# Attention scores from three bf16 parts, the mask on VectorE, and GpSimd taking all low parts of the probabilities, in a macaron block

## What was changed

Query and key are split into three bf16 parts instead of two fp32r parts, with six products of parts stacked as 96 contraction rows, three rows of bias, and three for the negated maximum (in the transposed scores). The two heads of a pair lie behind each other in the free dimension instead of in different partitions. The mask matmuls of `scores` are gone and VectorE adds the mask in PSUM ahead of the maxima; `scores_t` keeps its mask matmuls. The third part of query and key takes one more ScalarE copy and one more VectorE subtraction. All low parts of the probabilities are on GpSimd. On VectorE the scaling of a context quarter, the layer-norm statistics and the normalisations stand in other places of the order.

```diff
-        mx = sb("mx", [P, 2, 2, 2, HALF], F32)
-        NM = sb("NM", [P, 2, 2, 2, 2, HALF], F32)
+        mx = sb("mx", [P, 2, 2, HALF, 2], F32)
+        mr = sb("mr", [P, 2, HALF, 2], F32)
+        NM = sb("NM", [P, 2, 2, 3, HALF, 2], BF16)
...
-        HL = sb("HL", [P, 2, 2, S], F32R)
+        HL = sb("HL", [P, 3, 2, S], BF16)
...
-        QS, e = place("QS", [P, 2, PAIRS, S], F32R, region)
-        KS, end = place("KS", [P, 2, PAIRS, S], F32R, e)
+        QS, e = place("QS", [P, 2, PAIRS, 2, S], BF16, region)
+        KS, end = place("KS", [P, 2, PAIRS, 2, S], BF16, e)
...
             def stack_rows(j, t):
-                for part, done in ((0, qk_hi), (1, qk_lo)):
-                    sp.wait_ge(done, 2 * (2 * j + t) + 2)
-                    for g, which in enumerate(((0, 0, 1), (0, 1, 0))[t]):
-                        for a in range(2):
-                            if which == part:
-                                row = 64 * a + HD * g
-                                sp.dma_start((QS, KS)[t][row:row + HD, j % 2].bitcast(F32),
-                                             HL[:, a, part, :].bitcast(F32)).then_inc(stk[t], 16)
+                for part, done, n in ((0, qk_hi, 2), (1, qk_mid, 1), (2, qk_lo, 1)):
+                    sp.wait_ge(done, n * (2 * j + t + 1))
+                    for g, which in enumerate(((0, 0, 1, 0, 2, 1), (0, 1, 0, 2, 0, 1))[t]):
+                        if which == part:
+                            sp.dma_start((QS, KS)[t][HD * g:HD * g + HD, j % 2], HL[:, part]).then_inc(stk[t], 16)
 
             def max_rows(c, hf):
                 sp.wait_ge(mt_copied, 2 * c + hf + 1)
-                for a in range(2):
-                    sp.dma_start(QS[64 * a + 50:64 * a + 52, c % 2, HALF * hf:HALF * hf + HALF, :].bitcast(F32),
-                                 MT[8 * a:8 * a + 8, :].bitcast(F32)).then_inc(m_rows, 16)
+                sp.dma_start(QS[6 * HD + 3:6 * HD + 6, c % 2, HALF * hf:HALF * hf + HALF], MT[:]).then_inc(m_rows, 16)
...
-                pool.tensor_tensor(Pl[:, p % 2], Pf[:, p % 2], Ph[:, p % 2], ALU.subtract).then_inc(pl_pool, 1)
+                pool.tensor_tensor(Pl[:, p % 2], Pf[:, p % 2], Ph[:, p % 2], ALU.subtract).then_inc(pl_done, 1)
...
                         p_low(c, 2 * u)
+                        p_low(c, 2 * u + 1)
...
-                    act.activation(HL[:, a, 0, :], ps[:, MISC, S * a:S * a + S], ACT.Identity,
+                    act.activation(HL[:, 0, a, :], ps[:, MISC, S * a:S * a + S], ACT.Identity,
                                    bias=bqk_s[:, 2 * t + a:2 * t + a + 1]).then_inc(qk_hi, 1)
+
+            def qk_middle(j, t):
+                act.wait_ge(qk_rest, 2 * (2 * j + t) + 2)
+                act.activation(HL[:, 1].rearrange("p a s -> p (a s)"), ps[:, MISC, :], ACT.Copy).then_inc(qk_mid, 1)
...
                         qk_high(c + 2, 0)
+                        qk_middle(c + 2, 0)
...
-                    inter_high(N + 1)
                     if last:
                         y_high(f + 1, 0, GATE)
+                    inter_high(N + 1)
...
+                    if u == 0 and batch(c + 1):
+                        qk_middle(c + 1, 1)
...
-            def qk_low(j, t):
+            def qk_remainder(j, t):
                 q = 2 * j + t
                 for a in range(2):
                     dve.wait_ge(qk_hi, 2 * q + 2)
-                    dve.scalar_tensor_tensor(out=HL[:, a, 1, :], in0=ps[:, MISC, S * a:S * a + S],
-                                             scalar=bqk_s[:, 2 * t + a:2 * t + a + 1], in1=HL[:, a, 0, :].bitcast(F32),
-                                             op0=ALU.add, op1=ALU.subtract).then_inc(qk_lo, 1)
...
+                dve.wait_ge(qk_mid, 2 * j + t + 1)
+                dve.tensor_tensor(HL[:, 2].rearrange("p a s -> p (a s)"), ps[:, MISC, :],
+                                  HL[:, 1].rearrange("p a s -> p (a s)"), ALU.subtract).then_inc(qk_lo, 1)
...
             def maxima(c, p):
                 hf, pp = p // HALF, p % HALF
                 dve.wait_ge(s_ready, 8 * c + p + 1)
-                dve.tensor_reduce(mx[:, hf, 1, :, pp], ps[:, SCORE:SCORE + 2, 0:256], AX.X, ALU.max)
-                dve.tensor_reduce(mx[:, hf, 0, :, pp], ps[:, SCORE:SCORE + 2, 256:384], AX.X, ALU.max).then_inc(mx_done, 1)
+                part = ps[:, SCORE:SCORE + 2, P:3 * P].rearrange("p a (b k) -> p a b k", b=2)
+                dve.tensor_tensor(part, part, mask[:].unsqueeze(1).unsqueeze(1).to_broadcast([P, 2, 2, P]),
+                                  ALU.add).then_inc(s_masked, 1)
+                dve.wait_ge(s_masked, 8 * c + p + 1)
+                dve.tensor_reduce(mx[:, hf, 1, pp, :], ps[:, SCORE:SCORE + 2, 0:256], AX.X, ALU.max)
+                dve.tensor_reduce(mx[:, hf, 0, pp, :], ps[:, SCORE:SCORE + 2, 256:384], AX.X, ALU.max).then_inc(mx_done, 1)
 
             def negative_max(c, hf):
                 dve.wait_ge(mx_done, 8 * c + 4 * hf + 4)
                 if c > 0:
                     dve.wait_ge(mt_ready, 2 * (c - 1) + hf + 1)
-                dve.tensor_scalar(NM[:, hf, :, :, 0, :].bitcast(F32R), mx[:, hf], -1.0, None, ALU.mult).then_inc(nm_done, 1)
-                dve.wait_ge(nm_done, 4 * c + 2 * hf + 1)
-                dve.scalar_tensor_tensor(out=NM[:, hf, :, :, 1, :].bitcast(F32R), in0=mx[:, hf], scalar=-1.0,
-                                         in1=NM[:, hf, :, :, 0, :], op0=ALU.mult, op1=ALU.subtract).then_inc(nm_done, 1)
-
-            def p_low(c, p):
-                k = 8 * c + p
-                dve.wait_ge(ph_done, k + 1)
-                if k >= 2:
-                    dve.wait_ge(pv_done, k - 1)
-                dve.tensor_tensor(Pl[:, p % 2], Pf[:, p % 2], Ph[:, p % 2], ALU.subtract).then_inc(pl_dve, 1)
-
-            def context(c, qq):
+                n = 4 * (2 * c + hf)
+                dve.tensor_scalar(NM[:, hf, :, 0], mx[:, hf], -1.0, None, ALU.mult).then_inc(nm_done, 1)
+                dve.wait_ge(nm_done, n + 1)
+                dve.scalar_tensor_tensor(out=mr[:], in0=mx[:, hf], scalar=-1.0, in1=NM[:, hf, :, 0],
+                                         op0=ALU.mult, op1=ALU.subtract).then_inc(nm_done, 1)
+                dve.wait_ge(nm_done, n + 2)
+                dve.tensor_copy(NM[:, hf, :, 1], mr[:]).then_inc(nm_done, 1)
+                dve.wait_ge(nm_done, n + 3)
+                dve.tensor_tensor(NM[:, hf, :, 2], mr[:], NM[:, hf, :, 1], ALU.subtract).then_inc(nm_done, 1)
+
+            def context_sums(c, qq):
                 k = QUARTERS * c + qq
                 dve.wait_ge(pv_done, 2 * k + 2)
+                if k > 0:
+                    dve.wait_ge(cx_done, k)
                 o = ps[:, VALUE, 0:8 * VP].rearrange("p (g v) -> p g v", v=VP)
                 dve.tensor_reduce(cs[:], o[:, :, 0:3 * HD].rearrange("p g (t d) -> p g d t", t=3),
                                   AX.X, ALU.add).then_inc(red_done, 1)
                 dve.reciprocal(rc[:], o[:, :, 3 * HD]).then_inc(rc_done, 1)
+
+            def context_scaled(c, qq):
...
+            dve.wait_ge(const_done, 3)
...
-                    k, q = (c - 1, 7) if u == 0 else (c, 2 * u - 1)
-                    if batch(k):
-                        p_low(k, q)
+                    if u == 1 and batch(c + 1):
+                        qk_low(c + 1, 1)
                     inter(N)
                     if u == 0 and batch(c + 2):
                         stats_att(c + 2)
...
                     if u == 0 and batch(c + 1):
                         v_add(c + 1)
                     if u == 3 and batch(c + 2):
-                        qk_low(c + 2, 0)
-                    if u == 1 and batch(c + 2):
-                        normalise_att(c + 2)
+                        qk_remainder(c + 2, 0)
+                    if u == 2 and batch(c):
+                        context_scaled(c, 0)
                     if u == 2 and batch(c - 1):
                         context_low(c - 1)
                     if batch(j):
...
                         negative_max(c, 1)
                     if u == 3 and batch(c + 1):
                         negative_max(c + 1, 0)
-                    if u == 1 and odd and f + 1 < 2 * TILES:
-                        stats(f + 1)
-                    if u == 2 and odd and f + 1 < 2 * TILES:
-                        normalise(f + 1)
+                    if u == 3 and batch(c + 2):
+                        qk_low(c + 2, 0)
                     inter(N + 1)
                     if f == 0 and n0 + 1 in ROUND_AT:
                         dequant(ROUND_AT[n0 + 1])
                     if u == 1 and batch(c + 2):
                         y_low_att(c + 2)
+                    k, q = value_pairs(c, u)
+                    if batch(k):
+                        context_sums(k, q // 2)
+                        if u != 1:
+                            context_scaled(k, q // 2)
+                    inter_low(N + 1)
                     if last:
                         y_low(f + 1, 0, GATE)
```

(128 more changed lines are left out.)

## The computation

```python
qkv = x @ Wqkv.T + b_qkv
scores = jnp.einsum('bqhd,bkhd->bhqk', q, k) * scale
scores = scores + bias[None, :, None, :]          # one slope per head, one value per key
scores = jnp.where(causal[None, None, :, :], scores, -1e9)
p = jax.nn.softmax(scores, axis=-1)
ctx = jnp.einsum('bhqk,bkhd->bqhd', p, v).reshape(B, S, D)
return ctx @ Wout.T + b_out
```

## The kernel as it stood

| | |
|---|---|
| median of 3 runs | 767.25 us (766.0 to 767.82) |
| profiled execution: its own time, and the span of its profile | 767.6 us, 765.8 us |
| TensorE matmul busy (share of the span), matmuls | 721.6 us (94%), 5152 |
| VectorE / ScalarE / GpSimd busy | 436.7 (57%) / 415.0 (54%) / 138.2 us (18%) |
| TensorE busy in the stretch from 500 to 600 us | 97.85 us of 100 |
| granted TensorE clock, mean | 1.00 of full speed |
| GpSimd, low part of the probabilities of one pair | 1695 ns, 32 times |
| ScalarE, one 128x512 copy out of PSUM (CT) | 582 ns |
| chain that ended last, by engine | TensorE 83%, VectorE 11%, issue 2%, ScalarE 2% |

### One profiled run, no edit

The page is one execution under the profiler, slowest core; times in us unless marked ns, Lnnn a source line. Parts: engine busy times, 40 slices in busy tenths (PEclk is TensorE's granted clock), DMA queues, the critical chain, the costliest instruction groups (busy, mean ns, idle before and its releaser), DMA issues.

```text
span 765.8 us, 13062 instructions
## 1 busy us (share of the span) xinstructions
PE 721.6 (94%) x5152; PEld 610.3 (80%) x5152; DVE 436.7 (57%) x861; ACT 415.0 (54%) x606; POOL 138.2 (18%) x126
## 2 busy tenths in 40 slices
PE   2898899999999999999899999999999999999997
PEld 1677788888788788788788788788788888888886
DVE  7788743565655666565666565666556453344333
ACT  2444433324777677677677677677676762223331
POOL 4434200110213213113213113212221110000000
PEclk9999999999999999999999999999999999999999
DMA  6421001402303203203203204103300000000000
GB/s 219 158 83 56 6 7 31 52 1 43 44 2 60 26 2 58 28 1 63 24 1 59 27 1 65 22 1 62 52 2 1 2 29 1 0 1 28 1 1 27
DMA packets 23011, 25.80 MB, mean 34 GB/s; under 512 B 2408, under 2 KB 19624, under 8 KB 22952
## 3 DMA queue, kind: packets, MB, share of 16 engines
q1 hardware_dynamic: 22952, 24.98, 16.7%
HBM read 9.83 MB, written 2.10 MB: 16 GB/s over the span
## 4 chain that ended last, share of the span: by engine, by line
PE 83%; DVE 11%; issue 2%; ACT 2%; DMA 1%; POOL 1%; DVEq 0%; SPq 0%
PE ps L759 43%; PE ps L795 7%; PE ps L798 7%; PE ps L797 7%; PE ps L901 3%; PE ps L896 3%; PE ps L921 3%; PE ps L862 2%; PE ps L857 2%; DVE dT L577 2%; DVE T L594 2%; PE ps L944 2%; DVE il L598 2%; PE ps L838 2%; DVE yn L563 1%
## 5 line engine op out<-in xcount | busy, mean ns | idle before, releaser
L759 PE MATMUL ps<-yT,WG 128*128 128x512 f32 x768 | 204.6, 402 | 3.2 <-issue 1.7
L759 PE MATMUL ps<-yT,WU 128*128 128x512 f32 x768 | 201.4, 398 | 0.5 <-DVE T L594 0.5
L795 PE MATMUL ps<-WD,ih 128*128 128x256 f32 x512 | 149.3, 292 | 17.8 <-DVE il L598 17.8
L759 PEld LDWEIGHTS ps<-yT,WU 128*128 128x128 f32 x768 | 142.0, 189 | 30.0 <-DVE T L594 1.0
L410 ACT ACTIVATE ih<-T 128x512 fp32r<-128x512 f32 x128 | 81.1, 633 | 151.8 <-DVE T L594 151.8
L759 PEld LDWEIGHTS ps<-yT,WG 128*128 128x128 f32 x768 | 136.0, 189 | 27.9 <-ACT T L406 2.2
L594 DVE TENSOR_TENSOR T<-ps,T 128x512 f32<-128x512 f32 x128 | 88.1, 688 | 119.9 <-PE ps L759 115.8
L406 ACT ACTIVATE T<-ps 128x512 f32<-128x512 f32 x128 | 76.6, 599 | 142.7 <-PE ps L759 142.3
L798 PE MATMUL ps<-WD,il 128*128 128x256 f32 x512 | 144.1, 281 | 0.0
L797 PE MATMUL ps<-WD,ih 128*128 128x256 f32 x512 | 143.8, 281 | 0.0
L598 DVE TENSOR_TENSOR il<-T,ih 128x512 fp32r<-128x512 f32 x128 | 91.8, 717 | 52.0 <-ACT ih L410 51.8
(11 more groups left out here) (96 smaller groups left out, 793.4 us busy)
## 6 DMA issues: line engine op xcount, KB each, us to landing
QS<-HL SPq DMA_DIRECT2D x48, 128.0 KB, 4.3
KS<-HL SPq DMA_DIRECT2D x48, 128.0 KB, 4.6
out<-X SPq DMA_DIRECT2D x8, 256.0 KB, 2.3
X<-in_x SPq DMA_DIRECT2D x1, 1536.0 KB, 9.8
pk<-in_gate_pk SPq DMA_DIRECT2D x4, 256.0 KB, 2.9
sc<-in_gate_sc SPq DMA_DIRECT2D x4, 256.0 KB, 2.9
pk<-in_up_pk SPq DMA_DIRECT2D x4, 256.0 KB, 2.9
sc<-in_up_sc SPq DMA_DIRECT2D x4, 256.0 KB, 3.3
```

Source lines behind the costliest of these rows:

```text
L759: mm = pe.matmul(out, w[:, a, kt, col], b(kt), start=(kt == 0 and j == 0), stop=(kt == KT - 1 and j == 2))
L795: pe.matmul(o, ih[:, N % 2, tok], WD[:, n, 0, :], start=(n == 0 and s % 2 == 0), stop=False, skip_group_check=True)
```

## Expected

TensorE was taken as the bound, busy 97.85 of 100 us from 500 to 600 us. 767 - 18 (mask matmuls) - 2 (bf16, shorter transposes) + 1 (loss) = about 748 us, range 738 to 760 us.

## On the chip

The edit saved 5.3% of the run time.

The kernel with the change takes 726.75 us (median of 4 runs, 726.56 to 726.86), beside 767.17 us before: 40.4 us less, ratio 0.947 with a 95% interval of 0.946 to 0.949. Forecast were 748 us and a range that ended at 738 us. The profiled execution took 726.73 us, its span is 724.9 us.

The account below looks back on a forecast made before the run.

Parts of the forecast that it names:

- the mask matmuls taken off TensorE: Two mask matmuls in each of 64 `scores`, 0.33 us a pair, 21 us in all, taken as 18 us saved.
- bf16 and shorter transposes: On TensorE, bf16 weights and 16 shorter pairs of maximum transposes may give 2 us more.
- 1 us of loss: Net of longer maxima, GpSimd's low parts, waits given back and new waits on VectorE: 1 us slower.
- the moved normalisation: Its new place on VectorE can give back most of the 5.5 us that TensorE waits on it.
- the low parts leaving VectorE: Removing 32 low parts of 0.95 us may give back some of the 17.8 us before the down products.
- new waits: Waits on the longer VectorE series take back as much as the removed waits give, or more.
- the longer maxima: Maxima take 1.8 us instead of 1.1 us, mostly hidden behind about 2.8 us of products between two `scores`.
- VectorE's added work: Mask additions, subtractions and small steps, less the low parts, add some 30 us net; VectorE ends near 62% busy.
- the price of one mask addition: A 128x512 addition out of PSUM on VectorE takes 0.69 us, 64 times, or 44 us.
- TensorE bounds these stretches: Where the change acts TensorE is busy 97.85 of 100 us, so removed matmuls should show nearly whole in the time.

## Afterwards

### Why the prediction was wrong

The forecast had the sign right and half the size: 20 us less instead of 40.4. It counted 18 us for the mask matmuls taken off TensorE, 2 us for bf16 and shorter transposes, and 1 us of loss for everything that VectorE's load and order would do.

**The main cause of the outcome is the new order on VectorE, and that is the step that failed.** Moved alone onto the kernel before (with one copy on ScalarE), it took the time from 767.7 to 747.7 us: 20 us, half of the gain. With the old order alone put back in the kernel after, the time rose by 38.3 us (726.75 to 765.1 us). The forecast had the rows of the waits in front of it, 17.8 us before the down products and 5.5 us before the attention transposes. It wrote that the moved normalisation would give back most of the second, that the low parts leaving VectorE would remove some of the first, and that new waits would take it all back and 1 us more. With the order alone the 17.8 us fell to 6.5 and the 5.5 us to nothing, and TensorE's busy time fell by 3.6 us. The forecast asked how much VectorE has to do. The waits came from what stood in front of one subtraction in VectorE's order: the scaling of the first context quarter waited 5.5 us in each of 7 steps for TensorE to transpose the context before, and the subtraction that the next down product needs stood behind it. VectorE was idle for 38.4 us there, which no load explains. With that scaling alone put back in the kernel after, it takes 746.6 us; with the normalisations and statistics alone, 747.2 us. The two halves are worth 20 us each there. In the second up to a third is the clock and no wait: after waits of up to 1.9 us for the normalised rows TensorE's granted clock fell four times to 1.2 of 2.4 GHz, 13.7 us in all, which can cost up to 6.8 us; neither the kernel before nor the one with the scaling alone put back has such falls.

**The three-part bf16 scores were sized at 2 us with the shorter transposes, and the trace shows some 14 to 16.** They cut TensorE's busy time by 14.1 us with the same number of matmuls, and a group of transposed scores with its mask pair, 64 in the kernel, went from 0.70 to 0.56 us. A weight load of bf16 takes 99 ns where one of fp32 takes 186, which fits; that the heads of a pair also lie in other rows was not separated from it. In the old order 6 us more of waits took from that, and the kernel with the stacks alone took 759.7 us, 8 us less than before. With the new order and the low parts on GpSimd beside it, mask still on TensorE, it took 731.7 us, 16 us less than with the new order alone, and TensorE's idle time was the same in both (27.9 and 27.7 us).

**The mask was sized at 18 us and is worth 5.** Put back on TensorE alone, the kernel takes 731.7 us instead of 726.75. Its pair of matmuls took 0.33 us in the kernel before, behind fp32 score matmuls, but 0.22 us behind bf16 ones: 14 us for 64, not 21. And VectorE pays 44.4 us of work for it: of the 9 us that are missing from the 14, 3 turn up as idle time of TensorE, and where the other 6 go stays open. The forecast took the longer maxima as mostly hidden behind the 2.8 us between two `scores`.

**The low parts on GpSimd were counted for next to nothing and are worth 10 us in this kernel:** with those of the odd pairs back on VectorE it takes 736.6 us, and the idle time in front of the transposed scores goes from 4.2 to 11.9 us. Whether they are worth anything in the new order with the mask still on TensorE was not measured. In the old order the same two moves, mask to VectorE and odd low parts to GpSimd, made the kernel slower by 5.4 us (759.7 to 765.1 us): what moving work is worth depends on the order that it is moved into.

One way along these steps adds up: 19.9 us for the order, 16.1 for the bf16 stacks and the low parts on GpSimd together, 4.9 for the mask, 41 us in all beside the 40.4 measured. The steps depend on each other (the order is worth 20 us in the kernel before and 38 in the kernel after, of which up to 3.4 are the clock), so another way would give other shares.

What held: VectorE's added work (30 us forecast, 30.7 measured) and the price of one mask addition (0.69 us, 0.694 measured), and that TensorE bounds these stretches.

### What to carry to other kernels

Where engines take their work in a fixed order, read the idle time of the engine that the bottleneck waits for, and what ended it, before its busy share: an instruction that waits long, with one behind it that the bottleneck needs, is worth moving, and here the new order gained 20 us with VectorE 57% busy and 38 us with it 64% busy. When work moves from a full engine to a half-full one, count how much of it lies in series ahead of each thing that the full engine waits for. A change of operand type can be worth more than dropping matmuls: here the bf16 parts took 14 us off TensorE's busy time without dropping one, and the mask matmuls that were dropped were worth 5 us.

### What the runs showed of the hardware

The attention normalisation, the same 128x256 instruction on VectorE, took 778 ns on average in the kernel before (401 to 1266 ns) and 408 ns in all 16 cases (405 to 411) with the new order alone. In the kernel before it starts 0.04 us after a subtraction of GpSimd with both inputs in SBUF; timeline, VectorE and then GpSimd:

```profile
424.08 1.59 DVE L563 TENSOR_SCALAR yn<-X,mva,rstda 128x256 f32<-128x256 f32 x2
```

```profile
424.04 1.16 POOL L342 TENSOR_TENSOR v<-v,Vx 128x512 f32<-128x512 f32 x1 [5.89 <-ACT Vx L425]
```

GpSimd's instruction ends at 424.04 + 1.16 = 425.20 us, and the second normalisation at 424.08 + 1.59 = 425.67 us, one undisturbed length of 0.41 us and 0.06 us more behind it: as if the first had come through only with the end of GpSimd's instruction. The Trainium skill, "SBUF — State Buffer", section "Who interferes with whom", says that a `tensor_scalar` of VectorE in a two-port mode and an instruction of GpSimd that reads SBUF take a shared pair of ports in turn, and that whoever comes second is blocked until the other ends; this timeline agrees, though no run here shows in which mode the normalisation ran. It is part of what the place of the normalisation was worth: TensorE waited for it up to 1.9 us with the old place, and a lengthening of 0.8 us for a pair is inside that. How much of the 20 us it makes was not tested.

TensorE's granted clock stayed at its upper level through waits of up to 1.1 us for these rows in the kernel before. With the old places of the normalisations in the kernel after, where such waits are up to 1.9 us, it fell to 1.2 GHz four times; in the stretch of 5 us in which the first fall begins TensorE was busy for 3.15 us. What exactly makes it fall is not shown: the kernel with only the bf16 stacks changed had a wait of 1.6 us for these rows and no such fall.
